# Fewer passes for FP4 rounding, a longer pipeline in the quantised MLP, and a preloaded activation table in sequence attention

## The diff under test

In sequence attention one instruction is added ahead of the loop, which names the activation table to load. In the MLP the rounding to the FP4 grid, seven comparisons added up and a sign, becomes another sequence: ScalarE forms |x| times 2^22 + 1 with one pass, and VectorE takes the larger of that and 2^22 + 1 and subtracts x, twice. The inverse scale is multiplied by a number just under one. The rounded h goes to a buffer of its own. The addition and the normalisation of a step move from tile n - 1 to tile n - 2, and on TensorE the contraction stands behind the expansion; gate and up share three PSUM banks instead of four, and the output of the contraction has two. The orders of ScalarE's list and of the loads change to fit.

```diff
+            nc.scalar.preload_act_table_set("natural_log_exp_and_others")
             act.wait_ge(consts, CONSTS)
             act.wait_ge(const_in, NCONST)
             with act.Fori(0, B) as b:
...
 
-    MID_HIGH = (5.0, 3.5, 2.5)
-    MID_LOW = (1.75, 1.25, 0.75, 0.25)
-    SCALE_STEPS, ROUND_STEPS = 3, 9
+
+
+    SPLIT = 2.0 ** 22 + 1.0
+    UNDER = 1.0 - 2.0 ** -23
+    SCALE_STEPS, ROUND_STEPS = 4, 2
...
+        hq = sb("hq", [P, U, F])
...
-        gate = psum("gate", [P, 1024])
-        up = psum("up", [P, 1024])
+        both = psum("both", [P, 1536])
+        gate, up = both[:, 0:F], both[:, 1536 - F:1536]
         xt_ps = psum("xt_ps", [P, 512])
         ht_ps = psum("ht_ps", [P, 1024])
-        y_ps = psum("y_ps", [P, 512])
-        turn_ps = [gate[:, 0:512], gate[:, 512:1024], up[:, 0:512], up[:, 512:1024]]
+        y_ps = [psum(f"y_ps{u}", [P, 512]) for u in range(U)]
+        turn_ps = [both[:, 0:512], both[:, 512:1024], both[:, 1024:1536], y_ps[0]]
...
 
         def scale_blocks(own, tmp, src, rows, n, scaled):
 
-            qn, _, _, _, amax, rsc = tmp
+            qn, _, amax, rsc = tmp
             nb = n // BLK
-            own.done(nc.vector.tensor_reduce(amax[0:rows, 0:nb], blocks(src), AX.X, ALU.max,
-                                             apply_absolute_value=True))
-            own.done(nc.vector.tensor_scalar(amax[0:rows, 0:nb], amax[0:rows, 0:nb], 1.0 / 6.0, 1e-12,
-                                             ALU.mult, ALU.max))
-            own.done(nc.vector.reciprocal(rsc[0:rows, 0:nb], amax[0:rows, 0:nb]))
-            nc.vector.tensor_tensor(blocks(qn[0:rows, 0:n]), blocks(src), wide(rsc[0:rows, 0:nb]),
-                                    ALU.mult).then_inc(scaled, 1)
-
-        def round_blocks(own, tmp, dst, rows, n, signed, at):
-
-
-
-
-
-            _, qa, qs, qt, amax, _ = tmp
-            own.eng.wait_ge(signed, at + 1)
-            a, t, sg = qa[0:rows, 0:n], qt[0:rows, 0:n], qs[0:rows, 0:n]
-            own.done(nc.vector.tensor_scalar(t, a, MID_HIGH[0], 2.0, ALU.is_gt, ALU.mult))
-            for m in MID_HIGH[1:]:
-                own.done(nc.vector.scalar_tensor_tensor(t, a, m, t, ALU.is_gt, ALU.add))
-            own.done(nc.vector.tensor_scalar(t, t, 2.0, None, ALU.mult))
-            for m in MID_LOW:
-                own.done(nc.vector.scalar_tensor_tensor(t, a, m, t, ALU.is_gt, ALU.add))
-            own.done(nc.vector.scalar_tensor_tensor(blocks(sg), blocks(sg), 0.5, wide(amax[0:rows, 0:n // BLK]),
-                                                    ALU.mult, ALU.mult))
-            return nc.vector.tensor_tensor(dst, t, sg, ALU.mult)
-
-        def magnitude_and_sign(act, tmp, rows, n, scaled, signed, at):
-            qn, qa, qs = tmp[:3]
+            scale, inverse = amax[0:rows, 0:nb], rsc[0:rows, 0:nb]
+            own.done(nc.vector.tensor_reduce(scale, blocks(src), AX.X, ALU.max, apply_absolute_value=True))
+            own.done(nc.vector.tensor_scalar(scale, scale, 1.0 / 6.0, 1e-12, ALU.mult, ALU.max))
+            own.done(nc.vector.reciprocal(inverse, scale))
+            own.done(nc.vector.tensor_scalar(inverse, inverse, UNDER, None, ALU.mult))
+            nc.vector.tensor_tensor(blocks(qn[0:rows, 0:n]), blocks(src), wide(inverse), ALU.mult).then_inc(scaled, 1)
+
+        def enlarge(act, tmp, rows, n, scaled, enlarged, at):
             act.wait_ge(scaled, at + 1)
-            nc.scalar.activation(qa[0:rows, 0:n], qn[0:rows, 0:n], ACT.Abs)
-            nc.scalar.activation(qs[0:rows, 0:n], qn[0:rows, 0:n], ACT.Sign).then_inc(signed, 1)
+            nc.scalar.activation(tmp[1][0:rows, 0:n], tmp[0][0:rows, 0:n], ACT.Abs, scale=SPLIT).then_inc(enlarged, 1)
+
+        def round_blocks(own, tmp, dst, rows, n, enlarged, at):
+            qn, ql, amax, _ = tmp
+            x, large = qn[0:rows, 0:n], ql[0:rows, 0:n]
+            own.eng.wait_ge(enlarged, at + 1)
+            for _ in range(2):
+                own.done(nc.vector.scalar_tensor_tensor(x, large, SPLIT, x, ALU.max, ALU.subtract))
+            return nc.vector.tensor_tensor(blocks(dst), blocks(x), wide(amax[0:rows, 0:n // BLK]), ALU.mult)
 
         @block.scalar
         def _(act):
...
                 nc.scalar.activation(hqT[0:FK[-1], u, NK - 1], ht_ps[0:FK[-1], FULL * P:NK * P], ACT.Copy)\
                     .then_inc(hT_out, 1)
 
-            def finish(n, u):
+            def deviation(n):
                 act.wait_ge(var_ready, n + 1)
                 nc.scalar.activation(std[:], mv[:, 1:2], ACT.Sqrt, bias=eps[:, 0:1]).then_inc(std_ready, 1)
+
+            def store(n, u):
                 act.wait_ge(yn_ready, n + 1)
                 act.dma_start(out_tm[bass.ds(n * P, P), :], yn[:, u]).then_inc(stored[u], 16)
 
             def step(n, u):
-                magnitude_and_sign(act, tmp_h, P, F, h_scaled, h_signed, n)
-                if has(n, 2):
-                    magnitude_and_sign(act, tmp_x, P, D, x_scaled, x_signed, n + 2)
                 if has(n, 1):
                     turned_x(n + 1, 1 - u)
                 if has(n, -1):
                     turned_h(n - 1, 1 - u)
+                if has(n, -3):
+                    store(n - 3, 1 - u)
+                enlarge(act, tmp_h, P, F, h_scaled, h_large, n)
+                if has(n, 2):
+                    enlarge(act, tmp_x, P, D, x_scaled, x_large, n + 2)
+                if has(n, -2):
+                    deviation(n - 2)
                 if has(n, 1):
                     gate_tanh(n + 1)
-                if has(n, -1):
-                    finish(n - 1, 1 - u)
 
             for k, (w_r, rows, n) in enumerate(W_JOBS):
-                magnitude_and_sign(act, tmp_h, rows, n, w_scaled, w_signed, k)
+                enlarge(act, tmp_h, rows, n, w_scaled, w_large, k)
             act.wait_ge(eps_set, 1)
-            magnitude_and_sign(act, tmp_x, P, D, x_scaled, x_signed, 0)
+            enlarge(act, tmp_x, P, D, x_scaled, x_large, 0)
+            enlarge(act, tmp_x, P, D, x_scaled, x_large, 1)
             turned_x(0, 0)
             gate_tanh(0)
-            magnitude_and_sign(act, tmp_x, P, D, x_scaled, x_signed, 1)
             over_steps(act, step)
             turned_h(TILES - 1, 1)
-            finish(TILES - 1, 1)
+            store(TILES - 3, 1)
+            for n in (TILES - 2, TILES - 1):
+                deviation(n)
+                store(n, n % U)
             for u in range(U):
                 act.wait_ge(stored[u], 16 * TILES // U)
 
...
                 scale_blocks(Steps(dve, vec_xs, SCALE_STEPS, n), tmp_x, x[:, u], P, D, x_scaled)
 
             def round_x(n, u):
-                round_blocks(Steps(dve, vec_xr, ROUND_STEPS, n), tmp_x, xq[:, u], P, D, x_signed, n)\
+                round_blocks(Steps(dve, vec_xr, ROUND_STEPS, n), tmp_x, xq[:, u], P, D, x_large, n)\
                     .then_inc(xq_ready, 1)
                 dve.wait_ge(xq_ready, n + 1)
 
             def hidden(n, u):
 
                 dve.wait_ge(tanh_out, n + 1)
-                nc.vector.scalar_tensor_tensor(h[:, u], th[:], 1.0, gate[:, 0:F], ALU.add, ALU.mult)\
+                nc.vector.scalar_tensor_tensor(h[:, u], th[:], 1.0, gate, ALU.add, ALU.mult)\
                     .then_inc(silu_half, 1)
                 dve.wait_ge(silu_half, n + 1)
-                nc.vector.scalar_tensor_tensor(h[:, u], h[:, u], 0.5, up[:, 0:F], ALU.mult, ALU.mult)\
+                nc.vector.scalar_tensor_tensor(h[:, u], h[:, u], 0.5, up, ALU.mult, ALU.mult)\
                     .then_inc(h_ready, 1)
 
             def join(n, u, loads):
 
                 dve.wait_ge(y_mm, n + 1)
                 dve.wait_ge(xr_in[u], 16 * loads)
-                nc.vector.tensor_tensor(y[:], xr[:, u], y_ps[:, 0:D], ALU.add).then_inc(y_ready, 1)
+                nc.vector.tensor_tensor(y[:], xr[:, u], y_ps[u][:, 0:D], ALU.add).then_inc(y_ready, 1)
                 dve.wait_ge(y_ready, n + 1)
                 nc.vector.bn_stats(stats[:], y[:]).then_inc(stats_ready, 1)
                 dve.wait_ge(stats_ready, n + 1)
...
                 scale_blocks(Steps(dve, vec_hs, SCALE_STEPS, n), tmp_h, h[:, u], P, F, h_scaled)
                 if has(n, 2):
                     scale_x(n + 2, u, before + 2)
-                round_blocks(Steps(dve, vec_hr, ROUND_STEPS, n), tmp_h, h[:, u], P, F, h_signed, n)\
-                    .then_inc(hq_ready, 1)
+                if has(n, -2):
+                    join(n - 2, u, before)
+                    dve.wait_ge(hT_mm, n - 1)
+                round_blocks(Steps(dve, vec_hr, ROUND_STEPS, n), tmp_h, hq[:, u], P, F, h_large, n).then_inc(hq_ready, 1)
                 if has(n, 2):
                     round_x(n + 2, u)
-                if has(n, -1):
-                    join(n - 1, 1 - u, before + u)
                 if has(n, 1):
                     hidden(n + 1, 1 - u)
-                if has(n, -1):
-                    norm(n - 1, 1 - u, before + u - 1 if has(n, -3) else None)
-
-            scale_x(0, 0, 1)
```

(69 more changed lines are left out.)

## What the kernel has to compute

```python
def fp4_quant_dequant(x):                       # blocks of 16 along the last axis
    xb = x.reshape(shape[:-1] + (shape[-1] // 16, 16))
    scale = jnp.maximum(jnp.max(jnp.abs(xb), axis=-1, keepdims=True) / 6.0, 1e-12)
    xn = xb / scale
    idx = jnp.searchsorted(_MID, jnp.abs(xn))   # _MID  = 0.25 0.75 1.25 1.75 2.5 3.5 5.0
    q = _GRID[idx] * jnp.sign(xn) * scale       # _GRID = 0 0.5 1 1.5 2 3 4 6
    return q.reshape(shape)

def _L1_ffn_ref(x, w_gate, w_up, w_down):       # x (4, 1024, 256), hidden width 704
    gate = fp4_linear(x, w_gate)                # fp4_linear quantises both of its operands
    y = fp4_linear(x, w_up)
    h = jax.nn.silu(gate) * y
    return fp4_linear(h, w_down)

def _L0_ffn_ref(x, ...):                        # layernorms, 16-head attention, then 8 experts
    hn = _layernorm(x, ln1_g, ln1_b)
    ...
    attn = jax.nn.softmax(scores, axis=-1)
    ...

x = _layernorm(x + _L0_attn_ref(x, ...), axis=-1)
x = _layernorm(x + _L0_ffn_ref(x, ...), axis=-1)
x = _layernorm(x + _L1_attn_ref(x, ...), axis=-1)
x = _layernorm(x + _L1_ffn_ref(x, ...), axis=-1)
```

## Where the time went without the edit

| what | value |
|---|---|
| median time, 3 runs | 8332.08 us |
| profiled execution: its own time, its span | 8336.08 us, 8334.2 us |
| first VectorE work of the MLP, last work of quantising its weights | 7558.48 us, 7641.95 us |
| 7800 to 8300 us, 500 us of MLP steps: PE, DVE, ACT busy | 296.30, 457.88, 162.76 us |
| the same stretch: granted TensorE clock, DMA share | 0.73, 0.06 |
| the same stretch: L2462 and L2466 to L2468 on h, one of them | 892 to 893 ns |
| the same stretch: the multiply of the block scales (L2445), one | 186 ns (h), 174 ns (x) |
| the same stretch: L2460 and L2463 on x, one | 285, 294 ns |
| the gate half of one expansion, at 8011.61 and at 8031.81 us | 2.63 and 4.38 us |
| tanh (L2484), its table load | 0.76, 1.28 us |

### Its profile

One profiled execution on the slowest core, in us unless ns is written; L12 is line 12 of the kernel. 1 busy time (PEld: TensorE's weight loads), 2 busy tenths in 40 slices (PEclk: granted clock), 3 DMA queues, 4 the chain that ended last, 5 costly groups with the idle time before them and its releaser, 6 DMA issues. The chain is left out here.

```text
span 8334.2 us, 114927 instructions
## 1 busy us (share of the span) xinstructions
PE 6373.8 (76%) x41100; PEld 3368.4 (40%) x41100; DVE 4169.4 (50%) x5845; ACT 3517.9 (42%) x3873; POOL 963.9 (12%) x924
## 2 busy tenths in 40 slices
PE   6767767776757677777769599999999999992555
PEld 3344424433412212121258355555555555551333
DVE  5355435444546262636411445545445454446998
ACT  1211121111114434342411377777777777781333
POOL 1011101100100000000010322222222222220000
PEclk9888988888879888897879799999999999995777
DMA  1000000000030211202245455555555555550000
GB/s 44 10 10 5 5 27 5 5 10 10 0 69 2 53 15 37 31 24 43 73 135 182 133 167 141 152 152 143 165 143 149 153 143 160 147 144 23 20 20 17
DMA packets 462080, 618.68 MB, mean 74 GB/s; under 512 B 188551, under 2 KB 339271, under 8 KB 444935
## 3 DMA queue, kind: packets, MB, share of 16 engines
q1 hardware_dynamic: 294774, 539.02, 23.1%
q10 hardware_dynamic: 163760, 64.82, 3.1%
q0 software_dynamic: 3072, 8.39, 0.3%
HBM read 352.10 MB, written 264.11 MB: 74 GB/s over the span
## 5 line engine op out<-in xcount | busy, mean ns | idle before, releaser
L422 ACT ACTIVATE fa_PT<-fa_ps_s 128x1024 f32<-128x1024 f32 x2048 | 1993.0, 1023 | 744.0 <-PE fa_ps_s L717 733.7
L538 DVE COPY fa_EV<-fa_ps_pv 128x512 f32<-128x512 f32 x1024 | 707.2, 691 | 1403.2 <-PE fa_ps_pv L730 1315.3
L717 PE MATMUL fa_ps_s<-fa_QM,fa_KS 128*128 128x256 bf16 x8192 | 1133.6, 276 | 167.9 <-DMA fa_QM<-fa_q 73.9
L730 PE MATMUL fa_ps_pv<-fa_PT,fa_VB 128*32 128x256 f32 x16384 | 1106.2, 388 | 3.1 <-DVE fa_EV L538 2.9
L717 PEld LDWEIGHTS fa_ps_s<-fa_QM,fa_KS 128*128 128x128 bf16 x8192 | 689.2, 98 | 753.3 <-ACT fa_PT L422 370.2
L1652 DVE TENSOR_REDUCE mo_mx<-mo_ps 128x1 f32<-128x512 f32 x1024 | 640.0, 683 | 369.6 <-PE mo_ps L1746 355.2
L1598 ACT ACTIVATE mo_shared<-mo_ps 128x1024 f32<-128x1024 f32 x512 | 496.2, 1021 | 672.5 <-PE mo_ps L1768 671.6
L1746 PE MATMUL mo_ps<-mo_KS,mo_QS 96*128 96x512 bf16 x1024 | 433.5, 450 | 276.4 <-DVE mo_mx L1652 171.4
L730 PEld LDWEIGHTS fa_ps_pv<-fa_PT,fa_VB 128*32 128x32 f32 x16384 | 429.7, 109 | 531.0 <-issue 262.6
L343 POOL TENSOR_TENSOR fa_VB<-fa_VT,fa_bv 64x128 f32<-64x128 f32 x512 | 251.2, 491 | 1756.7 <-PE fa_ps_pv L730 1726.8
L2651 PE MATMUL qm_y_ps<-qm_wdT,qm_hqT 128*128 128x256 f32 (+1 forms) x384 | 181.4, 650 | 248.4 <-ACT qm_hqT L2489 248.4
(11 more groups left out here) (379 smaller groups left out, 8913.2 us busy)
## 6 DMA issues: line engine op xcount, KB each, us to landing
fa_KS<-fa_k SPq DMA_DIRECT2D x256, 384.0 KB
fa_QM<-fa_q SPq DMA_DIRECT2D x1024, 64.0 KB
fa_k<-fa_PK SPq DMA_DIRECT2D x32, 1536.0 KB, 7.0
fa_q<-fa_PQ SPq DMA_DIRECT2D x192, 256.0 KB, 4.3
ex_w<-in_moe_w SPq DMA_DIRECT2D x46, 1024.0 KB, 6.4
fa_k<-fa_PK SPq DMA_DIRECT2D x32, 1024.0 KB, 9.3
fa_nd<-fa_EV ACTq DMA_DIRECT2D x1024, 32.0 KB, 2.8
fa_ND<-fa_nd SPq DMA_DIRECT2D x32, 1024.0 KB, 5.0
```

The source lines that it names most:

```text
L422: nc.scalar.activation(PT[:, k % RING], ps_s[:, k % 2], ACT.Exp, scale=C ** -0.5).then_inc(probs, 1)
L538: nc.vector.tensor_copy(EV[:, ch % 2, at:at + 2].rearrange("p u g i -> p (u g i)"), ps_pv[:, j % 2])\
L717: ins = nc.tensor.matmul(ps_s[:, k % 2, 256 * c:256 * c + 256].rearrange("p (g i) -> p g i", g=G), KS[:, ch % 2, 4 * q + c].rearrange("p a ...
L730: ins = nc.tensor.matmul(ps_pv[32 * c:32 * c + 32, (k // 2) % 2, 256 * (k % 2):256 * (k % 2) + 256], VB[:, ch % 2, 4 * q + c], PT[:, k % R ...
```

## Expected

VectorE was taken to set the MLP's pace, with TensorE close behind after the change. Gains of 237 (steps), 43 (weights), 5 (pipeline start) and 26 us (loads) took 311 from 8332, giving 8021; predicted 8025 us, range 7975 to 8085.

## Timing with the edit

The kernel now needs 4.4% less time.

The changed kernel takes 7986.6 us, the median of 4 runs (7981.94 to 7991.68), beside 8354.79 us before (median of 4, 8305.86 to 8401.15). The ratio is 0.956 with a 95% interval of 0.9499 to 0.9621. The profiled execution took 7981.94 us, with a span of 7980.2 us against 8334.2 us before.

| stretch | before | after | shorter by |
|---|---|---|---|
| start to the first normalisation of sequence attention | 2363.5 us | 2353.8 us | 9.7 us |
| from there to the first VectorE work of the MLP | 5195.0 us | 5189.7 us | 5.3 us |
| MLP: quantising the weights | 83.5 us | 41.0 us | 42.5 us |
| MLP: to the first block maximum of h | 32.0 us | 26.1 us | 5.9 us |
| MLP: 31 steps, from the first of these maxima to the last | 633.8 us | 350.5 us | 283.3 us |

A forecast was written before the change was run, and what follows sets the result against it.

The forecast's parts named there:

- the preload: Sequence attention: 20 table loads between a logarithm and its exponential go, 1.28 us each, 26 us in all.
- VectorE sets the pace of the MLP, before and after: MLP steps: VectorE paces a 20.19 us step; its work falls to about 12.2 us, TensorE next at 11.9 us.
- A step of 12.8 us: MLP: each of 32 steps falls from 20.19 to 12.8 us, as VectorE and TensorE come close; 237 us gained.
- The order as a matter of clock alone: MLP, TensorE: contraction put behind expansion shrinks idle stretches and should bring a better clock than 0.73; no separate gain given.
- a step of 23.0 us in which the engines take turns: MLP rival: shared gate and up bank and two-step lag make engines alternate, 8348 us total; within 1% had chance 0.03.
- The weights and the start of the pipeline: MLP before the first step: quantising the weights, 83.5 us, loses 43 us; the pipeline's start perhaps 5 us.

## Looking back

### Why the prediction was right, and where its sum was off

The prediction was 8025 us in a range of 7975 to 8085 us, and the measured median is 7986.6 us, in the lower part of the range. The forecast took 311 us off; between the two profiled executions 354 us went. That the time came out so near is in part luck: the steps gave 46 us more than forecast, while the stretch that was to gain 26 us from the preload became only 5.3 us shorter, and 17 us came from the start and the end of the kernel, for which nothing was forecast.

**The main cause.** The kernel became 4.4% faster (ratio 0.956, 0.9499 to 0.9621) because VectorE's rounding work in the MLP was cut and, with it, the round trip from h through ScalarE and TensorE back to VectorE was taken off the path. Neither alone does it. A step took 20.44 us before, 20.08 us with the new rounding alone (old lists and buffers; ratio 0.9921), 19.55 us with the new order alone (new lists, lag and buffers with the old rounding; one run), and 11.31 us with both. Of the 354 us between the two profiled executions 339 lie in the MLP, 283 of them in its 31 steps.

**VectorE sets the pace of the MLP, before and after.** This held. It was busy 457.88 of 500 us before and 283.11 of 300 us after, and one more pass of 0.9 us a step, put into the changed kernel, made a step 0.81 us longer.

**A step of 12.8 us.** This term was mis-sized: it measured 11.31 us, and 283 us were gained in the steps where 237 us were forecast. The forecast began at 20.19 us, one step read from a timeline, where the mean is 20.44 us. It took 8.2 us of passes off the whole step, added 0.36 us for two short multiplies and took off as much for gaps; that leaves 12.0 us and not the 12.2 us that it names. And it kept the waits that were in the step: with the new order and the old rounding a step is 19.55 us, and 19.55 less 8.2 us is 11.3 us, what was measured. Last, 0.6 us were added because TensorE, put at 11.9 us a step, seemed close. It was not: at a granted clock of 0.93 instead of 0.73 it is busy 9.5 us a step, and the contraction that took 5.68 us after a wait of 8.24 us takes 2.95 us right behind the expansion.

**The order as a matter of clock alone.** Here the reasoning was incomplete, though the outcome was right. The forecast named the new order as something that shortens TensorE's idle stretches, and a step of 23.0 us in which the engines take turns as the way to lose. Something like it happens when the order is left as it was: with the new rounding alone VectorE works 11.3 us a step and waits 8.8 us, 5.3 for tanh and 3.5 for the contraction's output. The order was not an improvement of the second rank but the condition for nearly all of the gain in the steps.

**Which part of the order.** ScalarE's, in the main; the forecast had named only TensorE's, contraction behind expansion. With ScalarE's old list put back into the changed kernel, quantising passes ahead of moving the turned tiles out of PSUM, a step is 15.27 us, 3.97 us more; with TensorE's old list put back, contraction ahead of expansion, it is 11.93 us, 0.62 us more. Those two do not add up to the 8.8 us between 11.31 and 20.08 us, and the timelines show why. Where ScalarE hands the turned tiles over late, a contraction in front of the expansion stands on the path to tanh: in the step read with the new rounding alone, tanh begins 16.2 us after the block maximum, in the step read with only ScalarE's old list it begins 11.65 us after it. These 4.55 us are nearly all of the 4.8 us between the two kernels' steps (20.08 and 15.27 us), and the contraction in front takes 5.52 us there, at a granted clock of 0.50 to 0.55. Where ScalarE hands them over early, the same contraction takes 3.05 us and fits almost into the slack. The lag of two tiles and the buffers were not put back by themselves. The 3.5 us of waiting for the contraction's output, which the lag removes, end before tanh is done, so they do not seem to lie on the path; that is read from the timeline and not shown by a run.

**The weights and the start of the pipeline.** 43 and 5 us were forecast, 42.5 and 5.9 us measured. In quantising the weights one pass follows another, and VectorE's wait for ScalarE in between became shorter too (3.77 to 1.97 us for each of the two larger weights), so that counting passes is enough.

**The preload.** 26 us were forecast from 20 loads between a logarithm and the exponential that needs it. Normalisations and inversions did become 31 us shorter in the changed kernel's profile (20.3 and 10.8 us). But sequence attention with the experts and feature attention behind it, to the MLP, was only 5.3 us shorter, because two of the four attention loops, one to a sequence, ran long at a low TensorE clock (granted 0.93 and 0.85 instead of 0.98), 30.2 us together. Loops of that kind appear in kernels with the preload (3 of 16) and without it (5 of 16), so they need no preload to appear; in the total its gain isn't shown.

On the sets, the Trainium skill, "ScalarE: Activation LUTs", section "Table sets: the hidden batching unit", has the logarithm and the exponential together in one set, so that one load serves both. The trace agrees: before there were loads at each of the two, after there is none inside the loop over sequences. The same page of the Trainium skill, section "What ACT_TABLE_LOAD costs", gives 1283 ns for a load and about 1380 ns more for a drain. The trace agrees with the first figure (1283 ns) and not with the second: before the change a load began 0.01 us after the logarithm and the exponential 0.01 us after the load, and an inversion lost 2.7 us with two exposed loads, 1.35 us each.

### What to carry to other kernels

When the engine that sets the pace loses nearly half of its work (here VectorE, from 18.7 to 10.7 us busy a step), look for the round trip that its work had hidden: here, with the old lists, lag and buffers, all but 0.4 of 9.1 us a step would have been handed back. In a list that one engine runs in order, put what another engine waits for (moving a turned tile out of PSUM) ahead of what can wait (a pass on data that has just been made); that was worth 3.97 us a step. And subtract removed passes from the engine's work, not from the step, which holds waits that may go with them.

### What the runs showed of the hardware

TensorE's granted clock stayed low in these runs while the engine was busy. In the fourth attention loop of the changed kernel TensorE had waited 4.38 us for a DMA and then began:

```profile
3804.97 1.89 PE L1769 MATMUL mo_ps<-mo_QS,mo_KS 99*128 99x512 bf16 x4 [4.38 <-DMA mo_QS<-mo_maxima]
```

The clock (third number from the end) in the stretches that follow:

```profile
3806.00:3830.00 24.00, 21.81 (x59) 4.46 (x56) 13.08 (x20) 7.75 (x8) 0.00 (x0) 0.50 0.00 0
3830.00:3850.00 20.00, 18.36 (x51) 3.74 (x51) 9.59 (x15) 5.81 (x6) 0.00 (x0) 0.50 0.00 1
...
3870.00:3880.00 10.00, 9.46 (x29) 1.88 (x29) 4.10 (x7) 1.94 (x2) 0.00 (x0) 0.50 0.00 1
3880.00:3900.00 20.00, 16.93 (x92) 4.19 (x90) 10.45 (x21) 11.63 (x12) 0.00 (x0) 0.96 0.02 4
```

For some 74 us it was granted 0.50, 1.2 GHz, with TensorE busy most of the time (21.81 of 24 us and 18.36 of 20 us in the first two of these stretches), and then it rose to 2.4 GHz. The same loop ran at 0.98 in all four sequences of the kernel before. What decides between the two was not found. In the eight kernels' profiles 8 of 32 loops were 7 to 27 us longer, with a granted clock of 0.83 to 0.93, and the two in the changed kernel (30.2 us) cost as much as the preload gained.
